# Last row of phase 3 ended in two parts of 512 columns

**Profiler page.** The page is one execution under the profiler, slowest core; times in us unless marked ns, Lnnn a source line. Parts: engine busy times, 40 slices in busy tenths (PEclk is TensorE's granted clock), DMA queues, the critical chain, the costliest instruction groups (busy, mean ns, idle before and its releaser), DMA issues.

```text
span 2173.3 us, 26168 instructions
## 1 busy us (share of the span) xinstructions
PE 2131.8 (98%) x9472; PEld 1757.3 (81%) x9472; DVE 1766.8 (81%) x1833; ACT 1574.5 (72%) x2199; POOL 59.5 (3%) x23
## 2 busy tenths in 40 slices
PE   7999999999999999999999999989999999999997
PEld 6788888888888888888888787868888888888885
DVE  7989696777675756667669999999899999998996
ACT  7878595766564645656568888878788788787884
POOL 0000000000000000000000101020000000000000
PEclk9999999999999999999999999999999999999998
DMA  9999797887776766888879999989999999999994
GB/s 370 397 341 366 245 360 254 272 297 237 262 263 202 249 208 194 267 271 281 310 233 373 353 386 367 362 296 376 384 394 385 384 398 378 396 386 384 398 378 194
DMA packets 206401, 698.27 MB, mean 321 GB/s; under 512 B 21568, under 2 KB 38336, under 8 KB 206272
## 3 DMA queue, kind: packets, MB, share of 16 engines
q1 hardware_dynamic: 205696, 696.34, 89.1%
q10 hardware_dynamic: 576, 0.26, 0.0%
HBM read 692.32 MB, written 4.19 MB: 320 GB/s over the span
## 4 chain that ended last, share of the span: by engine, by line
PE 83%; DVE 8%; issue 4%; DMA 3%; POOL 2%; ACT 1%; SPq 0%; ACTq 0%; POOLq 0%
PE acc L553 82%; DVE raw_r L461 5%; DMA raw<-AT 3%; POOL rstd L262 2%; PE acc L523 1%; DVE stats L391 1%; PE acc L532 0%; DVE rows L366 0%; DVE w_lo L348 0%; DVE y_r L419 0%; DVE turn L360 0%; DMA bias_sb<-bias 0%; ACT rows L301 0%; ACT hi L322 0%; ACT hi L319 0%
## 5 line engine op out<-in xcount | busy, mean ns | idle before, releaser
L461 DVE TENSOR_TENSOR raw_r<-raw,hi 128x1024 fp32r<-128x1024 f32 x1312 | 1547.2, 1219 | 123.3 <-ACT hi L322 52.3
L322 ACT ACTIVATE hi<-raw 128x1024 fp32r<-128x1024 f32 x800 | 834.4, 1058 | 229.5 <-PE acc L553 223.2
L553 PE MATMUL acc<-hi,w_hi 128*128 128x512 f32 x2048 | 598.0, 391 | 11.5 <-DVE w_lo L348 10.5
L553 PE MATMUL acc<-raw_r,w_hi 128*128 128x512 f32 x2048 | 597.8, 391 | 3.7 <-DVE raw_r L461 3.2
L553 PE MATMUL acc<-hi,w_lo 128*128 128x512 f32 x2048 | 595.6, 390 | 0.0
L319 ACT ACTIVATE hi<-raw 128x1024 fp32r<-128x1024 f32 x512 | 536.0, 1050 | 27.0 <-DMA raw<-AT 15.4
L553 PEld LDWEIGHTS acc<-hi,w_hi 128*128 128x128 f32 x2048 | 383.5, 188 | 92.9 <-issue 11.3
L553 PEld LDWEIGHTS acc<-raw_r,w_hi 128*128 128x128 f32 x2048 | 383.1, 188 | 91.2 <-DVE raw_r L461 12.4
L553 PEld LDWEIGHTS acc<-hi,w_lo 128*128 128x128 f32 x2048 | 385.3, 188 | 80.7
L553 PE MATMUL acc<-hi,feats_r 128*128 128x512 f32 x1024 | 316.1, 390 | 0.0
L553 PE MATMUL acc<-raw_r,feats_r 128*128 128x512 f32 x1024 | 315.4, 389 | 0.5 <-DVE raw_r L461 0.5
(11 more groups left out here) (43 smaller groups left out, 216.1 us busy)
## 6 DMA issues: line engine op xcount, KB each, us to landing
raw<-AT SPq DMA_DIRECT2D x800, 512.0 KB, 5.0
raw<-A SPq DMA_DIRECT2D x512, 512.0 KB, 5.4
feats<-x SPq DMA_DIRECT2D x16, 256.0 KB, 12.0
out<-rows SPq DMA_DIRECT2D x8, 512.0 KB, 6.5
rows<-d ACTq DMA_DIRECT2D x1, 96.0 KB, 3.5
rows<-filt ACTq DMA_DIRECT2D x1, 96.0 KB, 5.2
w_sb<-weight ACTq DMA_DIRECT2D x1, 64.0 KB, 2.6
bias_sb<-bias ACTq DMA_DIRECT2D x1, 0.5 KB, 6.1
```

What stands on the lines that cost most here:

```text
L322: act.activation(slot(hi, n, HI_RING), slot(raw, n, RAW_RING), ACT.Copy).then_inc(hi_ready, 1)
L461: dve.tensor_tensor(slot(lo, n, RAW_RING), slot(raw, n, RAW_RING), slot(hi, n, HI_RING).bitcast(F32), ALU.subtract).then_inc(lo_ready, 1)
L553: done = pe.matmul(acc[into][:, h, :], w, tile[:, h * BANK:(h + 1) * BANK], start=start, stop=False, skip_group_check=True)
```

**Starting point.**

| what | value |
|---|---|
| median of 3 runs | 2174.22 us (2174.09 to 2174.43) |
| profiled execution: its own time | 2175.08 us |
| profiled execution: span in the trace | 2173.3 us |
| TensorE matmuls busy | 2131.8 us (98%) |
| VectorE busy | 1766.8 us (81%) |
| ScalarE busy | 1574.5 us (72%) |
| GpSimd busy | 59.5 us (3%), 16 powers among it |
| granted TensorE clock over the span | 0.996 |

**Computes.**

```python
def layer0(x, d_list, adj, weight, filt, bias):
    xw = x @ weight
    Vxw = adj @ xw
    scale = jnp.sum(d_list * filt * d_list, axis=0)
    return adj @ (scale[:, None] * Vxw) + bias
def layer1(X, H):
    msg = jnp.matmul(H.T, X)
    inv_deg = 1.0 / H.sum(axis=0)
    inv_deg = jnp.where(jnp.isinf(inv_deg), 0.0, inv_deg)
    return msg * inv_deg[:, None]
x = _layernorm(x + layer0(x, L0_gnn_d_list, adj, L0_gnn_weight, L0_gnn_filt, L0_gnn_bias))
x = _layernorm(x + layer1(x, adj))
```

**Patch.** The last four units of the last row are multiplied bank by bank: twelve matmuls into bank 0, then twelve into bank 1. Each bank (four tiles of 128) then has its own copy, transposes, statistics, power, shift, norm and store. The transposes of bank 0 stand between the matmuls of bank 1, two units before its end. The sum of the two parts of x1 is written to `rows` during the last eight units, and multiplying by `inv_deg` and adding to that sum become one instruction for each tile. VectorE does all steps of both parts up to the variance before it makes the first shift. Of the last part's four tiles ScalarE norms two and VectorE two. In the diff, the semaphores whose names begin with `part_` are left out of the declarations.

```diff
--- before.py
+++ after.py
@@ -211,11 +211,37 @@
         x1_hi_ready = sem("x1_hi_ready")
         x1_ready = sem("x1_ready")
         deg_step = sem("deg_step")
+
+        bank_done = sem("bank_done")
...
+        part_normed = sem("part_normed")
+        rest_normed = sem("rest_normed")
         stored = [sem(f"stored{k}") for k in range(2)]
 
 
         COPY, TURN, TAKE = 7, 5, 12
         DEG = ends[1, NC - 1] + 2 * UNITS
+        LAST = NC - 1
+        SUM_X1 = TOTAL - UNITS
+        PARTS = (range(HALF), range(HALF, UNITS))
+
+        BY_DVE = 2
+
+        def part_of(tensor, k):
+            return tensor[:, k * BANK:(k + 1) * BANK]
+
+        def few(tensor, k):
+            return tensor[:, k * HALF:(k + 1) * HALF]
 
         block = ctx.enter_context(nc.Block())
 
@@ -242,10 +268,14 @@
                     if c is not None:
                         sp.wait_ge(normed, norm_no(3, c) + 1)
                         sp.dma_start(out_chunks[c], rows[:, c % 2, :, :]).then_inc(stored[c % 2], 16)
-            sp.wait_ge(normed, 2 * NC)
-            sp.dma_start(out_chunks[NC - 1], rows[:, (NC - 1) % 2, :, :]).then_inc(stored[(NC - 1) % 2], 16)
+            for k, tiles in enumerate(PARTS):
+                sp.wait_ge(part_normed, k + 1)
+                if k:
+                    sp.wait_ge(rest_normed, 1)
+                at = slice(tiles[0], tiles[-1] + 1)
+                sp.dma_start(out_chunks[LAST][:, at, :], rows[:, LAST % 2, at, :]).then_inc(stored[LAST % 2], 16)
             for k in range(2):
-                sp.wait_ge(stored[k], 16 * (NC // 2))
+                sp.wait_ge(stored[k], 16 * (NC // 2) + 16 * (k == LAST % 2))
 
         @block.gpsimd
         def _(pool):
@@ -255,11 +285,15 @@
                                base=0, pattern=[[-1, P]], channel_multiplier=1).then_inc(consts_ready, 1)
             pool.memset(minus_half[:, :], -0.5).then_inc(consts_ready, 1)
             pool.wait_ge(consts_ready, CONSTS)
-            for e in range(2 * NC):
+            for e in range(2 * NC - 1):
                 pool.wait_ge(var_ready, e + 1)
                 if e:
                     pool.wait_ge(normed, e)
                 pool.tensor_tensor(rstd[:, :], var[:, :], minus_half[:, :], ALU.pow).then_inc(rstd_ready, 1)
+            pool.wait_ge(normed, 2 * NC - 1)
+            for k in range(2):
+                pool.wait_ge(part_var, k + 1)
+                pool.tensor_tensor(few(rstd, k), few(var, k), few(minus_half, k), ALU.pow).then_inc(part_rstd, 1)
 
         @block.scalar
         def _(act):
@@ -337,8 +371,19 @@
                     r = due(2, n, TAKE + 14)
                     if r is not None:
                         round_x1(r)
-            copy_out(3, NC - 1)
-            norm_rows(2 * NC - 1, range(UNITS)).then_inc(normed, 1)
+            act.wait_ge(turned, turn_no(3, LAST))
+            for k in range(2):
+                if k:
+                    act.wait_ge(unit_done, TOTAL)
+                else:
+                    act.wait_ge(bank_done, 1)
+                act.activation(part_of(turn, k), part_of(flat(main_of(3, LAST)), k), ACT.Copy).then_inc(part_copied, 1)
+            for k, tiles in enumerate(PARTS):
+                act.wait_ge(part_shift, k + 1)
+                for t in tiles[:HALF - BY_DVE * k]:
+                    done = act.activation(rows[:, LAST % 2, t, :], rows[:, LAST % 2, t, :], ACT.Identity,
+                                          bias=shift[:, t:t + 1], scale=rstd[:, t:t + 1])
+                done.then_inc(part_normed, 1)
 
         @block.vector
         def _(dve):
@@ -413,6 +458,35 @@
                 dve.wait_ge(rstd_ready, e + 1)
                 dve.scalar_tensor_tensor(out=shift[:, :], in0=mean2[:, :], scalar=-0.5, in1=rstd[:, :],
                                          op0=ALU.mult, op1=ALU.mult).then_inc(norm_ready, 1)
+
+            def sum_x1():
+                dve.wait_ge(stored[LAST % 2], 16 * (LAST // 2))
+                dve.tensor_tensor(rows[:, LAST % 2, :, :], by_row(x1_hi, LAST).bitcast(F32),
+                                  by_row(x1_lo, LAST).bitcast(F32), ALU.add).then_inc(x1_summed, 1)
+
+            def end_part(k, tiles):
+                dve.wait_ge(part_turned, k + 1)
+                for t in tiles:
+                    at = LAST * UNITS + t
+                    done = dve.scalar_tensor_tensor(out=rows[:, LAST % 2, t, :], in0=by_tile(main_of(3, LAST))[:, t, :],
+                                                    scalar=inv_deg[:, at:at + 1], in1=rows[:, LAST % 2, t, :],
+                                                    op0=ALU.mult, op1=ALU.add)
+                done.then_inc(part_summed, 1)
+                dve.wait_ge(part_summed, k + 1)
+                for t in tiles:
+                    done = dve.bn_stats(stats[:, t, :], rows[:, LAST % 2, t, :])
+                done.then_inc(part_stats, 1)
+                dve.wait_ge(part_stats, k + 1)
+                mine = stats[:, tiles[0]:tiles[-1] + 1, :]
+                dve.tensor_tensor(few(gap, k), mine[:, :, 1], mine[:, :, 4], ALU.subtract)
+                dve.tensor_tensor(few(var, k), mine[:, :, 2], mine[:, :, 5], ALU.add).then_inc(part_moments, 1)
+                dve.wait_ge(part_moments, k + 1)
+                dve.scalar_tensor_tensor(out=few(gap, k), in0=few(gap, k), scalar=0.25, in1=few(gap, k),
+                                         op0=ALU.mult, op1=ALU.mult)
+                dve.tensor_scalar(few(var, k), few(var, k), 1.0 / P, EPS, ALU.mult, ALU.add).then_inc(part_spread, 1)
+                dve.wait_ge(part_spread, k + 1)
+                dve.tensor_tensor(few(var, k), few(var, k), few(gap, k), ALU.add).then_inc(part_var, 1)
+                dve.tensor_tensor(few(mean2, k), mine[:, :, 1], mine[:, :, 4], ALU.add).then_inc(part_mean, 1)
 
             def lower_x1(I):
                 dve.wait_ge(x1_hi_ready, I + 1)
@@ -502,15 +576,22 @@
                         lower_x1(r)
                     if n == DEG:
                         invert_degrees()
-            e = 2 * NC - 1
-            take_msg(NC - 1)
-            add_x1_hi(NC - 1)
-            add_x1_lo(NC - 1)
-            statistics(e, range(UNITS)).then_inc(stats_ready, 1)
-            moments(e)
-            spread(e)
-            variance(e)
-            shifts(e)
+                    if n == SUM_X1:
+                        sum_x1()
+            dve.wait_ge(norm_ready, 2 * NC - 1)
+            dve.wait_ge(x1_summed, 1)
+            for k, tiles in enumerate(PARTS):
+                end_part(k, tiles)
+            for k in range(2):
+                dve.wait_ge(part_mean, k + 1)
+                dve.wait_ge(part_rstd, k + 1)
+                dve.scalar_tensor_tensor(out=few(shift, k), in0=few(mean2, k), scalar=-0.5, in1=few(rstd, k),
+                                         op0=ALU.mult, op1=ALU.mult).then_inc(part_shift, 1)
+            dve.wait_ge(part_shift, 2)
+            for t in PARTS[1][HALF - BY_DVE:]:
+                done = dve.tensor_scalar(rows[:, LAST % 2, t, :], rows[:, LAST % 2, t, :], rstd[:, t:t + 1],
+                                         shift[:, t:t + 1], ALU.mult, ALU.add)
+            done.then_inc(rest_normed, 1)
 
         @block.tensor
         def _(pe):
@@ -531,6 +612,14 @@
                     at = slice(t * P, (t + 1) * P)
                     done = pe.transpose(into[:, at], turn[:, at], ident[:, :])
                 done.then_inc(turned, 1)
+
+            def transpose_part(k):
+                pe.wait_ge(part_copied, k + 1)
+                into = flat(main_of(3, LAST))
+                for t in PARTS[k]:
+                    at = slice(t * P, (t + 1) * P)
+                    done = pe.transpose(into[:, at], turn[:, at], ident[:, :])
+                done.then_inc(part_turned, 1)
 
             def take_acc(phase, I):
 
@@ -562,7 +651,7 @@
                 if dual:
                     into[1] = side_of(I)
                 first = {op: b == (first_dual[I] if dual and op else begins[phase, I]) for op in ops}
-                for u in range(UNITS):
+                for u in range(UNITS if b < len(blocks) - 1 else HALF):
                     n = UNITS * b + u
                     r = due(1, n, TURN)
                     if r is not None:
@@ -595,7 +684,25 @@
                     for op in ops:
                         done = multiply(into[op], slot(lo, n, RAW_RING), w[op][0], False)
                     done.then_inc(unit_done, 1)
-            transpose(3, NC - 1)
+            for k in range(2):
+                for u in range(HALF, UNITS):
+                    n = TOTAL - UNITS + u
+                    at = slice(LAST * CHUNK + u * P, LAST * CHUNK + (u + 1) * P)
+                    into = acc[main_of(3, LAST)][:, k, :]
+                    pe.wait_ge(hi_ready, n + 1)
+                    for w in (x1_hi[:, at], x1_lo[:, at]):
+                        pe.matmul(into, w, part_of(slot(hi, n, HI_RING), k), start=False, stop=False,
```

(25 more changed lines are left out.)

**Outcome.** New time over old: 0.9969, so close to no change.

The median fell from 2174.18 us to 2167.46 us (8 runs each, 2166.71 to 2168.49 after), a ratio of 0.9969 with a 95% interval of 0.996 to 0.9978: faster by 6.7 us.

A forecast was written before the change was run, and what follows sets the result against it. TensorE was taken to bound the kernel up to its last matmul, with the 17.4 us serial chain behind it setting the end. The chain was to lose 6.3 to 7.3 us, taken as 6.8, giving 2167.4 us, range 2166.0 to 2169.5.

The forecast's parts named there:

- part 0's transposes put between them: Last two units of bank 1: turning part 0 before them delays them by about 0.6 us, half of the eight transposes.
- The extra sum of x1 on VectorE: Last eight units: 1.2 us more on VectorE, which runs several units ahead there, so it should cost nothing.
- VectorE's steps at 2.4 us for each part: After each part's transposes: four fused steps and four statistics at about 0.21 us each, plus 0.75 of moments.
- part 1's transposes: Behind the last matmuls, ending near 2156.5: half a copy and half the transposes bring 2157.9.
- part 1's variance: End of VectorE's steps on part 1: ready near 2160.3, with part 0 through near 2157.7.
- Part 0's power held up by VectorE: GpSimd's power for part 0 meets VectorE's work on part 1 and ends near 2161.5; the open term.
- Part 1's power, its shift and two norms on ScalarE: End of the chain before the second store: power ends near 2162.8, shift and two norms bring 2163.9.
- The second store: End of the span: with half the bytes, it lands about 3.2 us after the norms.
- The way to a slower time: Last 24 matmuls at 0.39 us without overlap (3.9 us), both powers 3.69 in sequence: about 2174.6; chance of slower 0.02.
- the 2167.0, which has the first power held: Second store's landing in the pessimistic order, at 2167.0; 2166.0 if the first power isn't held.

**Why the prediction was right, and what it had wrong inside.**

The main cause: behind the last matmul stands a serial chain over four engines and the store (17.4 us before), and the change ends the row in two parts, so that the steps of one part run on one engine while those of the other part run on the next. With the two parts, the early start of the first and the halved stores, and none of the lighter steps, the stretch from the start of the last 24 matmuls to the end of the span fell from 22.96 to 18.5 us; that is about 4.4 of the 6.7 us gained, and 4.42 by the medians. The lighter steps alone (x1 summed ahead and fused, two tiles normed on VectorE) brought 1.9, and 2.1 by the medians. The two together make 6.3 to 6.5, so they nearly add up.

Inside the 4.4, the largest piece is the bank order, which lets the first part start before the last matmul: 2.3, measured by putting the unit order back in the change. The second, smaller store is 0.74, measured by one store at the end. If these add up, about 1.4 is left. No run took it apart, but the traces of the kernel before and of the one with the two parts alone show steps that make it up. The first part's copy and four transposes take 0.60 us each where the whole took 1.02 and 1.09 (0.9 less). VectorE's steps up to the last variance take 7.6 us instead of 6.3 (1.3 more). From that variance to the first norm pass 0.2 us instead of 1.95, because part 0's power ran earlier and part 1's runs beside the norms (1.8 less). The row of before for the last variance, whose end is 2164.47, is

```profile
2164.30 0.17 DVE L410 TENSOR_TENSOR var<-var,gap 128x8 f32<-128x8 f32 x1
```

The predicted 2167.4 us was met (2167.46). The mechanism, a serial chain cut in two halves, was right; that the time was met to 0.1 us is luck, because terms inside were off in both directions and cancelled. The moments below are those of the change's trace, moved by 0.81 us so that the last 24 matmuls start together in both traces.

- The matmuls keep their pace, and part 0's transposes put between them add about 0.6 us: right. The last 24 matmuls with the four transposes take 6.09 us against 5.60, 0.5 more, and this is not even on the path.
- The extra sum of x1 on VectorE costs nothing: right. VectorE finishes its last unit 1.49 us before the last 24 matmuls begin, and 1.50 in the kernel before.
- VectorE's steps at 2.4 us for each part: too small. From fused step to fused step a part takes 2.78, since a fused step costs 0.28 (1.12 for four) and not the 0.21 taken from the statistics, and the first of them starts 0.50 after its transposes. So the path was another one too: part 1's transposes were done at 2157.8, as predicted (2157.9), and were to start part 1 on VectorE, but VectorE was with part 0 until 2158.3. The late start (0.4) and the longer part (0.35) brought part 1's variance at 2161.1, not 2160.3.
- Part 0's power held up by VectorE until about 2161.5: wrong, and this is the step that failed. It took 1.01 us beside part 1's fused steps and was done at 2159.5. So the 3.69 us of the earlier output rows do not come from VectorE being busy as such; the traces point to which operands VectorE reads there. In the kernel before, one of the longest powers (4.29) and the one of the row before the last stand among these neighbours:

```profile
1335.59 0.68 DVE L348 TENSOR_TENSOR w_lo<-y,w_hi 128x512 fp32r<-128x512 f32 x1
1335.75 4.29 POOL L262 TENSOR_TENSOR rstd<-var,minus_half 128x8 f32<-128x8 f32 x1 [106.16 <-DVE var L410]
1336.19 2.35 DVE L461 TENSOR_TENSOR raw_r<-raw,hi 128x1024 fp32r<-128x1024 f32 x2
...
2092.69 0.16 DVE L410 TENSOR_TENSOR var<-var,gap 128x8 f32<-128x8 f32 x1
2092.77 2.35 DVE L461 TENSOR_TENSOR raw_r<-raw,hi 128x1024 fp32r<-128x1024 f32 x2
2092.93 3.69 POOL L262 TENSOR_TENSOR rstd<-var,minus_half 128x8 f32<-128x8 f32 x1 [84.27 <-DVE var L410]
2096.65 0.17 DVE L414 SCALAR_TENSOR_TENSOR shift<-mean,rstd 128x8 f32<-128x8 f32 x1 [1.53 <-POOL rstd L262]
```

  At 2092.93 two subtractions of two SBUF operands, 1.22 us each, were running or queued. The power ended 1.50 us after the second of them, close to the 1.64 that it takes alone, so it did not get through between the two. All fifteen powers of the earlier rows end 1.50 us after the last such subtraction. At 1335.75 the one that was running was short (0.68 us), and the power had not advanced beside it either. With the lighter steps undone, part 0's power began beside an instruction of the same length, a 0.68 us multiplication that reads the accumulator in PSUM and one SBUF operand, and took 1.01 us. That speaks against the length of VectorE's instruction and for its operands. The fused step of the change reads the accumulator in PSUM and one SBUF tile, with a column of scalars. It is not shown that the column count has no part in it: all fifteen held powers have 8 columns, and no power of 4 columns began beside such a subtraction.

  The Trainium skill says in "SBUF — State Buffer", section "Who interferes with whom", that a VectorE instruction with two SBUF inputs contends with a GpSimd instruction that reads SBUF, and that one with at most one SBUF input, outside the two-port modes, does not; the 3.69 and the 1.01 agree. The same page of the Trainium skill has it in "Summary: rules for kernel authors" that of two such instructions the second to issue blocks until the first has finished. One row does not agree with that, as far as GpSimd's recorded spans can be trusted: with the lighter steps undone, a 0.69 us addition of two SBUF operands started 0.56 us into a power of 1.01, and was not longer than one alone.
- Part 1's power, its shift and two norms on ScalarE as the end of the path ahead of the store: wrong in kind, nearly right in size. The path runs from VectorE's last variance straight to part 0's shift, because VectorE makes no shift before part 1's variance, and then through six norms on ScalarE in one run (2.41 us); part 1's shift was ready about 0.4 before ScalarE could use it. The last norm ended at 2163.7, where 2163.9 was predicted.
- The second store about 3.2 us after the last norm, a term for which the prediction gives no working beyond the 3.7 of the whole store: 2.94.
- The way to a slower time, matmuls that stop overlapping when they stay in one bank: not seen. In the change they follow one another every 0.23 us:

```profile
2149.53 0.39 PE L694 MATMUL acc<-hi,feats_r 128*128 128x512 f32 x1
...
2149.76 0.39 PE L694 MATMUL acc<-hi,y_r 128*128 128x512 f32 x1
```

Summed up, the end of the span was predicted between 2166.0 and 2167.0, with 2166.5 as the forecast, and came at 2166.6: VectorE's last variance was 0.8 later than predicted; against the 2167.0, which has the first power held, the power that nothing held and the shorter landing more than paid that back.

**What to carry to other kernels.**

A kernel that is bound by one engine for 98% of its span still ends in a chain in which every engine waits for the one before; cutting the last piece in two and letting the halves run behind one another brought about 4.4 us here, against a chain of 17.4 us, more than making its steps lighter (1.9). As far as the pieces add up, more than half of that (2.3) came from finishing the first half before the last matmul. Once it is cut, look for the engine without gaps (VectorE, 2154.72 to 2160.41) and cost its steps from rows of the same operation. A slow row of a contended instruction should be priced from rows in which it ran beside the same kind of instruction, operand by operand, and not by whether the other engine is busy.

**What the runs showed of the hardware.**

The first fused step that read PSUM with a column of scalars started 0.48 to 0.51 us after its transposes ended, in the change, with one store and with the lighter steps alone, while a plain multiplication in the same place started 0.04 (before) and 0.09 us (two parts without the lighter steps) after them. Columns of scalars do not bring it by themselves: VectorE's two norms take two of them each, and started 0.03 us after the shift that they wait for (2161.62, 2161.65). Why is open; it was not tried.

The power on 4 columns took 1.01 us and on 8 columns 1.64, both with nothing holding it: an estimate from these two, if it is linear, is 0.16 a column over a base near 0.4.

The passes of 512 columns on VectorE came every 0.73 us (2154.17, 2154.90, with the two parts alone), more than half of the 1.26 of a pass of 1024 in the kernel before, so splitting a plain pass in two cost about 0.2 us.
